# Graph stage of a GNN and MoE-attention kernel: the next tile's turn ahead of the counting loop, the transform as nine pieces per block

**Profiler page.** The page is one execution under the profiler, slowest core; times in us unless marked ns, Lnnn a source line. Parts: engine busy times, 40 slices in busy tenths (PEclk is TensorE's granted clock), DMA queues, the critical chain, the costliest instruction groups (busy, mean ns, idle before and its releaser), DMA issues.

```text
span 2908.6 us, 53598 instructions
## 1 busy us (share of the span) xinstructions
PE 2785.6 (96%) x20209; PEld 1607.8 (55%) x20209; DVE 1939.5 (67%) x4509; ACT 1348.7 (46%) x2633; POOL 378.5 (13%) x262
## 2 busy tenths in 40 slices
PE   5999979999999999999999999999999999999988
PEld 2554555656565656565655555555555555555544
DVE  7886877575756566666666666666675757575765
ACT  3434545353544444444444453535353535353664
POOL 1001031011111111111111111111010101020120
PEclk9999999999999999999999999999999999999999
DMA  4322254212121212121202030303030303030354
GB/s 135 100 68 73 85 119 98 55 42 61 36 67 36 66 36 66 32 71 32 71 26 76 24 78 24 78 20 82 20 83 20 83 16 87 15 87 15 94 101 120
DMA packets 94385, 181.65 MB, mean 62 GB/s; under 512 B 8450, under 2 KB 56118, under 8 KB 94012
## 3 DMA queue, kind: packets, MB, share of 16 engines
q1 hardware_dynamic: 46300, 121.19, 14.3%
q10 hardware_dynamic: 43664, 41.61, 6.2%
q0 software_dynamic: 4176, 15.49, 2.8%
HBM read 160.98 MB, written 22.40 MB: 63 GB/s over the span
## 4 chain that ended last, share of the span: by engine, by line
PE 84%; DVE 7%; ACT 4%; issue 3%; DMA 1%; DVEq 1%; POOL 0%; ACTq 0%; POOLq 0%
PE ps L1905 28%; PE ps L1940 28%; PE ps L1923 7%; PE ps L2009 4%; PE ps L1993 3%; PE ps L1994 3%; PE ps L1974 3%; PE ps L2089 2%; PE ps L1743 1%; PE ps L1815 1%; PE ps L2067 1%; DVE h_lo L985 1%; DVE h_hi L983 1%; ACT pT L1562 1%; PE ps L1718 1%
## 5 line engine op out<-in xcount | busy, mean ns | idle before, releaser
L1905 PE MATMUL ps<-wo_hi,og_hi 128*128 128x512 f16 x1280 | 485.0, 379 | 2.9 <-DVE arena L1322 2.2
L1940 PE MATMUL ps<-wqkv_hi,xT_hi 128*128 128x512 f16 x1280 | 485.1, 379 | 0.0
L1940 PE MATMUL ps<-wqkv_hi,xT_lo 128*128 128x512 f16 x1280 | 485.1, 379 | 0.0
L1940 PE MATMUL ps<-wqkv_lo,xT_hi 128*128 128x512 f16 x1280 | 485.0, 379 | 0.0
L1905 PE MATMUL ps<-wo_hi,og_lo 128*128 128x512 f16 x1280 | 484.8, 379 | 0.0
L1905 PE MATMUL ps<-wo_lo,og_hi 128*128 128x512 f16 x1280 | 484.7, 379 | 0.0
L1560 ACT ACTIVATE p<-ps,consts 125x500 f32<-125x500 f32 x400 | 269.3, 673 | 267.5 <-PE ps L1994 157.4
L1236 DVE TENSOR_TENSOR pT<-p,pT 125x500 f16<-125x500 f32 x400 | 309.0, 788 | 97.9 <-ACT pT L1562 97.1
L829 POOL TENSOR_TENSOR wo_lo<-stage,wo_hi 128x1024 f16<-128x1024 f32 x64 | 136.3, 2129 | 1395.3 <-ACT stage L1595 1395.3
L1242 DVE SCALAR_TENSOR_TENSOR arena<-ps,arena 125x512 f32<-125x512 f32 x312 | 214.1, 687 | 147.8 <-PE ps L1905 147.8
L1562 ACT ACTIVATE pT<-ps,consts 125x500 f16<-125x500 f32 x400 | 269.8, 675 | 0.0
(11 more groups left out here) (271 smaller groups left out, 5055.3 us busy)
## 6 DMA issues: line engine op xcount, KB each, us to landing
go_b<-goT_dram ACTq DMA_DIRECT2D x160, 250.0 KB, 4.6
stage<-wqkv SPq DMA_DIRECT2D x120, 320.0 KB, 3.0
stage<-wo SPq DMA_DIRECT2D x64, 512.0 KB, 3.9
xb<-x SPq DMA_DIRECT2D x20, 448.0 KB
a_dram<-h_hi SPq DMA_DIRECT2D x10, 560.0 KB
h_lo<-a_dram SPq DMA_DIRECT2D x10, 560.0 KB
x_dram<-xb SPq DMA_DIRECT2D x10, 500.0 KB
x_dram<-rowvecs POOLq DMA_DIRECT2D x10, 500.0 KB, 19.3
```

Of the source, the lines that this page charges most:

```text
L1905: last = pe.matmul(ps[:, 6 + half, :], o_part_[:, j % 2, k, a, :], w_part[:, k, half * HALF:(half + 1) * HALF], start=(k == 0 and o_part_ ...
L1940: last = pe.matmul(ps[:, values_bank(h, i), :], x_part[:, k, i, :], w_part[:, k, 2 * P:WQKV], start=(k == 0 and x_part is xT_hi and w_part ...
```

**Timings so far.**

| what | value |
|---|---|
| median of three runs | 2912.87 us |
| time of the profiled execution | 2910.55 us |
| its span | 2908.6 us |
| TensorE busy | 2785.6 us (96%) |
| VectorE busy | 1939.5 us (67%) |
| ScalarE busy | 1348.7 us (46%) |
| mean granted TensorE clock | 0.994 |
| 120 to 160 us: TensorE, VectorE, ScalarE busy | 35.89, 34.20, 15.19 us of 40 |

**Task.**

```python
def _L0_gnn_ref(x, edge_index, W, b):          # x is already normalised by rows; edges plus self loops
    h = jnp.einsum('nd,od->no', x, W) + b
    deg = jnp.zeros((num_nodes,), dtype=h.dtype).at[row].add(1.0)
    deg_inv_sqrt = deg ** (-0.5)
    norm = deg_inv_sqrt[row] * deg_inv_sqrt[col]
    msg = norm[:, None] * h[col]
    return jax.ops.segment_sum(msg, row, num_segments=num_nodes)

x = x + _L0_gnn_ref(_layernorm(x, axis=-1), edge_index, L0_gnn_W, L0_gnn_b)   # 1250 nodes, 1024 features, 40000 edges
x = x + _L0_ffn_ref(_layernorm(x, axis=-1)[None], ...)
```

**Patch.** The turn of tile b + 1 moves from behind the counting loop of block b to ahead of it (but for block 0), and with it ScalarE's high halves, now ahead of copying out the block's sums. The transform becomes one stream of pieces: nine places in the fixed part of each block instead of seven there and one behind the loop, so a tile's eight steps can cross from one block to the next, and all eighty are placed by the last block. ScalarE's raw copy, its high halves of the adjacency and VectorE's low halves are placed to match; nothing of what is computed changes.

```diff
--- before.py
+++ after.py
@@ -37,6 +37,7 @@
 LEAD = 6
 STEP = 2
 FIXED = VB * LEAD
+PIECES = (1, 4, 7, 11, 14, 18, 21, 25, 28)
 ROUND = VB * STEP
 RING = 10
 SUM_BANKS = (VB + 1) // 2
@@ -1029,11 +1030,11 @@
                     elif again:
                         dve.wait_ge(hot_used[slot], again)
                     one_hot(slot, firsts[v] + s, v, b % 2)
-                    if number == 9:
+                    if number == (2 if b >= 2 else 9):
                         low_of_turned(b, 0, 6)
-                    if number == 15 and b >= 2:
+                    if number == 10 and b >= 2:
                         a_low(b - 2)
-                    if number == 22 and b + 1 < NT:
+                    if number == (18 if b else 22) and b + 1 < NT:
                         scale_of_tile(b + 1)
                     if b == 0 and number in TRANSFORM_LOW:
                         low_of_transform(3 + TRANSFORM_LOW.index(number))
@@ -1430,23 +1431,32 @@
             act.wait_ge(bias_in, 32)
             for row in (0, 32):
                 act.activation(bias_rows[row:row + 1, :], bias_f32[row:row + 1, :], ACT.Copy, scale=SW).then_inc(bias_high, 1)
+            def raw_of_transforms(b, places):
+                for place in places:
+                    piece = len(PIECES) * (b - 1) + place
+                    if b and piece % KD == KD - 1 and piece < NT * KD:
+                        keep_raw(piece // KD)
+
             for b in range(NT):
+                if b >= 2:
+                    a_high(b - 2)
+                raw_of_transforms(b, range(4))
                 if b >= 1 and b + 1 < NT:
                     tile_statistics(b + 1)
                 if b + 1 < NT:
                     normalise_tile(b + 1)
+                raw_of_transforms(b, range(4, len(PIECES)))
+                if 0 < b < NT - 1:
+                    high_of_turned(b + 1, 0, 6)
                 for part in range(SUM_BANKS):
                     take_sums(b, part)
-                if b + 1 < NT:
-                    high_of_turned(b + 1, 0, 6)
-                if b >= 1:
-                    keep_raw(b - 1)
-                    a_high(b - 1)
+                if b == 0:
+                    high_of_turned(1, 0, 6)
+            a_high(NT - 2)
             a_high(NT - 1)
 
             act.wait_ge(many_marked, 1)
             act.activation(deg[:, :], ps[0:T, 5, 0:NT], ACT.Sqrt).then_inc(deg_root, 1)
-            keep_raw(NT - 1)
             act.wait_ge(dis_ready, 1)
             for t in range(NT):
                 if t == 4:
@@ -1756,7 +1766,6 @@
                 if b == NT - 1:
                     last.then_inc(deg_ready, 1)
 
-            parts = {4: 0, 7: 1, 11: 2, 15: 3, 19: 4, 23: 5, 27: 6}
             pe.wait_ge(zeros_ready, 1)
             pe.wait_ge(pads_ready, 5)
             turn_tile(0, 0, xb[:, 0, :], 6)
@@ -1770,13 +1779,17 @@
                         pe.wait_ge(window_out, SUM_BANKS * (b - 1) + v // 2 + 1)
                     pe.wait_ge(hot_ready, ROUND * before + FIXED * b + number + 1)
                     count(number % RING, v, v % 2 == 0 and s == 0)
-                    if number in parts and b >= 1:
-                        if b == 1 and parts[number] == 0:
+                    if b and number in PIECES:
+                        piece = len(PIECES) * (b - 1) + PIECES.index(number)
+                        if piece == 0:
                             pe.wait_ge(wg_split, KD)
                             pe.wait_ge(bias_rows_ready, 1)
-                        transform(b - 1, range(parts[number], parts[number] + 1))
+                        if piece < NT * KD:
+                            transform(piece // KD, range(piece % KD, piece % KD + 1))
                     if number == 29 and b >= 2:
                         degrees(b - 2)
+                if 0 < b < NT - 1:
+                    turn_tile(b + 1, 0, xb[:, (b + 1) % 2, :], 6)
                 if b + 1 < NT:
                     following = rounds_of(pe, b + 1)
                 with pe.Fori(0, rounds) as i:
@@ -1789,15 +1802,10 @@
                                      skip_group_check=True)
                     if v % 2 or v == VB - 1:
                         last.then_inc(window_counted, 1)
-                if b + 1 < NT:
-                    turn_tile(b + 1, 0, xb[:, (b + 1) % 2, :], 6)
-                if b >= 1:
-                    transform(b - 1, range(7, KD))
-            transform(NT - 1, range(0, 3))
+                if b == 0:
+                    turn_tile(1, 0, xb[:, 1, :], 6)
             degrees(NT - 2)
-            transform(NT - 1, range(3, 7))
             degrees(NT - 1)
-            transform(NT - 1, range(7, KD))
 
             pe.wait_ge(many_found, 1)
             pe.matmul(ps[0:1, 7, 0:1], many[:, 0:1], ones16[:, 0:1], start=True, stop=True).then_inc(many_summed, 1)
```

**Estimate beforehand.** VectorE and TensorE run almost in step in the ten counting blocks, TensorE becoming the closer bound. Blocks -0.5, last block -1.5 and earlier scaling of h -2.5 sum to -4.5 us: 2908.4 us, range 2901 to 2915.

**After the run.** Run time stayed within half a per cent, up by 0.2%.

The changed kernel takes 2917.32 us (median of 20 runs, 2913.86 to 2919.69), the kernel before 2911.73 us beside it. The ratio is 1.002 with a 95% interval of 1.0014 to 1.0026: 5.6 us slower, outside the predicted range and on the other side.

The account below looks back on a forecast made before the run.

Parts of the forecast that it names:

- TensorE gets 1.3 us more per block and two waits, and its slack in the loop absorbs them: Counting blocks: nine pieces at 1.30 us for eight, +1.3 us; TensorE's loop slack and the turn stand against this.
- The blocks take 20.5 us before and stay near that: Counting blocks: six take 122.9 us, 20.5 each; expected 0 to -4 us over all of them, taken as -0.5.
- VectorE can get back about 4 us, not more: Counting blocks: VectorE waited 4.2 us for TensorE's counts over nearly nine blocks, so better order returns about 4 us.
- The first count of each block waits for the copied sums, about 0.9 us: Block start: turn and last piece no longer cover copying out the sums, so TensorE waits about 0.9 us for ScalarE.
- The next tile's first step still waits for the raw copy: Inside a block: next tile's first piece, three counts behind the last piece, still waits; TensorE's earlier raw-copy wait was 7.0 us.
- Every block alike: Counting blocks: one figure for all, each staying near 20.5 us, with no block singled out but the last.
- The last block saves 1.5 us, the tail 2.5 us: Last block loses one piece and has no turn, -1.5 us; scaling of h starts about 250.2 instead of 252.77, -2.5 us.
- That 2.5 us is carried through to the end: After the scaling of h: its 2.5 us earlier start reaches the kernel's end, since all later work hangs on it.
- The other side: Counting blocks: ring of ten can't absorb nine pieces and both waits; eight blocks grow 1.3 us each; 2919 us; slower: 0.15.

Follow-up runs that it names:

- the shifted eight pieces: Against the changed kernel with eight pieces per block instead of nine: transform stream six places later, tile boundary in mid-block; 2910.37 us, 1.0001 of the kernel before.

**Why the prediction was wrong.**

The prediction expected blocks that stay near 20.5 us, a gain of 4.5 us at the end of the stage, and 2908.4 us in all; it gave the slower side, 2919 us, little weight. The measured time was 2917.3 us. The main cause is the ninth piece of the transform (the multiplication of a tile by the weights, cut into pieces that stand between the counts): with it TensorE's program for a block, with its waits, became longer than VectorE's, and blocks 1 to 8 grew from 162.7 to 169.6 us, 6.9 us. With eight pieces per block and all else of the change kept, but for the last tile's transform which went back behind the loops, blocks 1 to 8 took 157.7 us, and the kernel took 2907.0 us, 0.9988 of the kernel before.

- **The step that failed: TensorE gets 1.3 us more per block and two waits, and its slack in the loop absorbs them.** The prediction charged all blocks together 0.5 us less. The slack was only about 0.3 us: ordinary blocks took 19.7 us with eight pieces, the turn (the transposes of the next tile) ahead of the loop and the same wait in mid-block, where VectorE sets the pace, and 20.7 us with nine. The 1.30 us of the piece came through with 1.0.
- **The blocks take 20.5 us before and stay near that.** The average was read as a rate. Blocks 2, 4, 6 and 8 took 20.0 us, and blocks 3, 5, 7 and 9 held slow stretches in which TensorE turned a tile in 1.77 us instead of 0.92, at half clock. The change removed these stretches, and the new order had its own bound of 20.7 us under them. The gain looked small and the loss looked covered, both for the same reason.
- **VectorE can get back about 4 us, not more.** The changed kernel gave nothing back here, but the bound is not contradicted. With eight pieces blocks 1 to 8 took 5.0 us less than before the change; up to 2.9 us of that is the three slow stretches among them (blocks of 20.94, 21.53 and 20.42 us against 20.0), which leaves the better order some 2 us.
- **The first count of each block waits for the copied sums, about 0.9 us.** Right in kind, and 0.7 us in size. It does not decide: it was as long in the fast eight-piece kernel. With the turn put back behind the loop, which covers this wait, and nine pieces kept, the kernel took 2920.5 us, no less than with the turn ahead.
- **The next tile's first step still waits for the raw copy (ScalarE's copy of the finished transform).** It did, 7.2 us over the stage. With eight pieces and the tile boundary in mid-block that wait stood in the trace (8.8 us), and blocks 3 to 8 took 19.74 us, as without it (19.78). There TensorE had slack for it: its ten counts in the loop took 1.38 us with the wait and 2.19 without. In the changed kernel nothing was left, and the wait lies on the chain that ended last, 1.1 us in block 3. So the ninth piece costs what it does together with this wait; nine pieces without the wait were not run.
- **Every block alike.** Blocks 1 and 5, 22.3 and 22.6 us, were not foreseen, and 3.6 of the 6.9 us lie in these two. In block 5 the boundary falls ahead of the next tile's statistics in ScalarE's program, and VectorE waits 2.9 us for the root; with the raw copy moved behind the statistics TensorE waited 3.2 us instead, and the block took 24.6 us. Block 1 holds two turns, and the first ran at half clock, 1.90 us against 1.01 for the second. With nine pieces and the turn behind the loop it held one, and took 20.4 us; with eight pieces and both turns it took 19.3. The shares of turn and clock in it were not taken apart.
- **The last block saves 1.5 us, the tail 2.5 us.** Both held: 1.9 us, and 2.6 us from the last copy of sums to the scaling of h.
- **That 2.5 us is carried through to the end.** It was not. The transform that went from the tail had kept TensorE busy, 12.2 of 16 us; left with 3.1 us of work it was at the lower clock, and the first 5.5 us of the aggregation (the product of the adjacency with the scaled h) ran at half rate. With useless matmuls up to the aggregation's start it ran at full clock from its first matmul and reached the selection, the next stage, 26.8 us later instead of 29.6: 2.8 us, which eat the tail's gain. Filler that left the last 6 us nearly empty did not bring the full clock back.
- **The other side: every block grows by 1.3 us, +10 us less the 4 of the end, 2919 us.** This total is close to the measured 2917.3, in part by luck. The blocks grew by 6.9 us and not by 10, and it kept a gain at the end that the lower clock took back.

The ledger of the two traces, in us: block 0 -0.8, blocks 1 to 8 +6.9, block 9 -1.9, tail -2.6, clock of the aggregation +2.8, together +4.4 at the first selection matmul. (The 0.8 of block 0 is no effect: kernels with the same block 0 ended it between 51.6 and 53.5 us.) The last 1.9 us of the span's 6.3 arise later, in stages that the change doesn't touch; 1.6 of them arise around 460 us, where the changed kernel ran some 3 us at half clock and the kernel before did not. What put the clock down there was not isolated.

**What to carry to other kernels.**

Before work is moved into a gap, add up each engine's program over one period of an undisturbed iteration, not over the average, and ask which engine is the bound after the move. Count an engine's waits into its program: here TensorE with its waits was within about 0.3 us of VectorE, and one piece of 1.3 us tipped it. One piece less per block kept the gain of the better order. And work that hides behind a wait may be what keeps TensorE at its full clock: when it goes, look at what runs right behind the hole.

**What the runs showed of the hardware.**

A later stage can be granted another clock when it starts some microseconds later. In a stage that the change doesn't touch, 456 to 476 us, the granted clock was 1.00 in the kernel before and 0.91 in the changed one (windows view, before and then after), and the lateness grew there from about 4.5 to 6.1 us:

```profile
456.00:476.00 20.00, 19.97 (x109) 10.23 (x107) 14.39 (x25) 10.02 (x19) 1.78 (x1) 1.00 0.16 31
```

```profile
456.00:476.00 20.00, 17.19 (x87) 8.75 (x86) 9.46 (x16) 6.17 (x15) 0.00 (x0) 0.91 0.35 80
```

TensorE had stood idle just before in both, for 2.58 us in the kernel before and for 2.78 us in the changed one. The kernel with the shifted eight pieces came to the selection at the time of the kernel before (281.6 and 281.8 us), had 1.00 in that stretch and ended level with it (spans of 2908.9 and 2908.6 us). The eight-piece kernel came 7.2 us early, had a granted clock of 0.57 from 448 to 456 us, and ended 3.6 early. In these traces the clock of the later stage went with such shifts; one profile per kernel can't say how regularly.

A second observation lay off the path. The subtraction that makes `aT_lo` takes VectorE 1.46 us as a rule. In the kernel before one of them took 5.11 us, and it began while GpSimd ran a large subtraction of its own (timelines of VectorE and of GpSimd):

```profile
238.94 5.11 DVE L1001 TENSOR_TENSOR aT_lo<-h_lo,aT_hi 125x1250 f16<-125x1250 f32 x1 [4.33 <-ACT aT_hi L1404]
```

```profile
238.67 4.07 POOL L788 TENSOR_TENSOR wsel_lo<-arena,wsel_hi 128x2048 f16<-128x2048 f32 x1
```

In the changed kernel the same one took 2.44 us, from 242.01, beside GpSimd's, which ran from 243.23 and took 5.14 us. So VectorE's was 3.65 us longer than usual where GpSimd's began first, and 1.0 us longer where its own began first. That the two engines hold each other up is what the overlap suggests; no run took one of them away.
